# Moving the B/C projection ahead of the output projection in a fused state-space and expert layer

## The diff under test

The B/C projection on TensorE moves from step 18 to step 14, and its copy on ScalarE from step 19 to step 14, ahead of the absolute value. VectorE's two additions of the output projection move from steps 16 and 18 to 17 and 19, and the statistics with the second one. The waits on the shared bank follow the new order: the output projection waits for `prow`, and the logits wait for the second addition.

```diff
@@ ScalarE, front(f, par, q)
-                if q == 19:
+                if q == 14:
                     act.wait_ge(proj_ready, f + 1)
                     nc.scalar.activation(prow[par][:], psF[:], ACT.Identity).then_inc(prow_kept, 1)
-                if q == 14:
                     act.wait_ge(z_done, f + 1)
                     nc.scalar.activation(tmp[:], acc[:], ACT.Abs).then_inc(sf, 1)
@@ VectorE, back(b, q)
-                if q in (16, 18):
+                if q in (17, 19):
                     h = q // 2 - 8
...
-                if q == 18:
+                if q == 19:
                     dve.wait_ge(ao_done, 2 * b + 2)
                     stats(1, cb, b, ao, mv[1], mv_ready[1])
@@ VectorE, after the loop
-            back(NB - 1, 16)
+            back(NB - 1, 17)
             sh_act(0, 0, 2)
-            back(NB - 1, 18)
+            back(NB - 1, 19)
@@ TensorE, front(f, par, q)
-                if q == 18:
+                if q == 14:
                     pe.wait_ge(z_done, f + 1)
-                    if f >= 2:
-                        pe.wait_ge(ao_done, 2 * (f - 1))
                     for c in range(C):
@@ TensorE, back(b, q, do_front)
                     elif do_front:
-                        pe.wait_ge(z_done, b + 3)
+                        pe.wait_ge(prow_kept, b + 3)
@@ TensorE, choose(b)
-                if b < NB - 3:
-                    pe.wait_ge(prow_kept, b + 4)
-                elif b < NB - 1:
+                if b < NB - 1:
                     pe.wait_ge(ao_done, 2 * (b + 2))
```

## What the kernel has to compute

```python
h  = silu(conv4(layernorm(x) @ in_proj.T))            # 512 inner channels
dt_in, B, C = split(h @ x_proj.T)                     # 1, 16, 16 columns
dt = softplus(dt_in @ dt_proj.T + dt_b)
state_t = exp(A * dt_t) * state_{t-1} + B_t * h_t     # 16 states per channel
y_t     = sum_n(state_t * C_t) + D * h_t
ao = silu(y) @ out_proj.T + layernorm(x)              # the residual of this layer
x1 = x + layernorm(ao)
out = x1 + layernorm(shared(layernorm(x1)) + routed(layernorm(x1)))
```

## Where the time went without the edit

| what | before |
|---|---|
| median of 3 runs | 1400.57 us (1397.12 to 1401.09) |
| profiled execution | 1401.09 us, span 1399.3 us |
| busy: PE, VectorE, ScalarE, GpSimd | 1167.4, 1098.0, 794.8, 1070.2 us |
| batch loop on GpSimd | about 45 to 981.5 us |
| GpSimd's weigh (L515), 256 of them | 605.5 us busy; waited 8.8 us for VectorE |
| GpSimd's B*h (L504), 112 of them | 270.4 us busy; waited 43.0 us for the first `bbc`, 30.5 us for VectorE |
| VectorE's scan (L1124), 256 of them | 2281 ns each |
| ScalarE: one decay call (L790, two a step), copy of `prow` (L697), absolute value (L700) | 0.68, 0.57, 1.90 us |
| VectorE: addition of the residual (L1082), statistics (L1040 to L1044) | 0.68, about 1.8 us |

### One profiled run, no edit

One profiled execution on the slowest core, in us unless ns is written; L12 is line 12 of the kernel. 1 busy time (PEld: TensorE's weight loads), 2 busy tenths in 40 slices (PEclk: granted clock), 3 DMA queues, 4 the chain that ended last, 5 costly groups with the idle time before them and its releaser, 6 DMA issues.

```text
span 1399.3 us, 15187 instructions
## 1 busy us (share of the span) xinstructions
PE 1167.4 (83%) x4798; PEld 516.0 (37%) x4799; DVE 1098.0 (78%) x1403; ACT 794.8 (57%) x1379; POOL 1070.2 (76%) x557
## 2 busy tenths in 40 slices
PE   5668677887886986987868688788999999999995
PEld 2212223222331421422323142233545656656663
DVE  4599899999999999999999999799241115776675
ACT  5758478778877877877967695645431111111111
POOL 0479999999999999999999999989023714555553
PEclk9889799999999999999989999899999999999998
DMA  3821210340250131042034015000278522222220
GB/s 109 275 69 47 106 61 1 107 150 1 72 185 1 63 135 61 4 150 106 1 107 136 0 63 190 36 1 32 102 259 300 174 67 75 82 81 80 84 63 15
DMA packets 72067, 127.65 MB, mean 91 GB/s; under 512 B 8759, under 2 KB 48448, under 8 KB 67904
## 3 DMA queue, kind: packets, MB, share of 16 engines
q1 hardware_dynamic: 60432, 103.72, 22.2%
q0 software_dynamic: 7152, 16.81, 3.7%
q10 hardware_dynamic: 4416, 6.29, 1.3%
HBM read 97.79 MB, written 31.76 MB: 93 GB/s over the span
## 4 chain that ended last, share of the span: by engine, by line
PE 39%; POOL 30%; DVE 15%; ACT 8%; issue 6%; DMA 1%; POOLq 0%; DVEq 0%; ACTq 0%; SPq 0%
POOL state L515 20%; PE psX L1683 10%; POOL bx L504 9%; DVE state L1124 8%; PE psX L1618 5%; PE psY L1565 3%; PE psY L1631 3%; PE psY L1700 2%; PE bank L1700 2%; PE bank L1522 2%; ACT psX L790 2%; DVE bx L1112 2%; POOL lt L520 2%; PE bank L1485 2%; DVE acc L1059 1%
## 5 line engine op out<-in xcount | busy, mean ns | idle before, releaser
L515 POOL TENSOR_TENSOR state<-state,cbc 128x1024 f32<-128x1024 f32 x256 | 605.5, 2390 | 8.9 <-DVE state L1124 8.8
L1124 DVE TENSOR_TENSOR_SCAN state<-psX,bx 128x1024 f32<-128x1024 f32 x256 | 579.6, 2281 | 15.8 <-ACT psX L790 9.3
L790 ACT ACTIVATE psX<-dt,aneg 128x511 f32<-128x511 f32 x512 | 330.9, 680 | 152.9 <-DVE state L1124 152.6
L504 POOL TENSOR_TENSOR bx<-xh,bbc 128x1024 f32<-128x1024 f32 x112 | 270.4, 2415 | 73.4 <-DMA bbc<-bc_rows 43.0
L1565 PE MATMUL psY<-state,ident 64*64 64x512 f32 x2048 | 282.4, 640 | 29.7 <-POOL state L515 29.2
L1522 PE MATMUL bank<-prow,ident 128*128 128x512 f32 x288 | 173.0, 685 | 115.3 <-DVE bx L1112 115.1
L1112 DVE TENSOR_TENSOR bx<-xh,bank 128x1024 f32<-128x1024 f32 x144 | 172.7, 1199 | 16.3 <-PE bank L1522 16.0
L1565 PEld LDWEIGHTS psY<-state,ident 64*64 64x64 f32 x2048 | 61.4, 137 | 212.3 <-issue 119.7
L995 ACT ACTIVATE sg<-psX 128x512 f32<-128x512 f32 x39 | 23.3, 597 | 196.9 <-PE psX L1683 191.5
L1522 PEld LDWEIGHTS bank<-prow,ident 128*128 128x128 f32 x288 | 49.5, 203 | 215.7 <-DVE bx L1112 183.9
L585 POOL DMA_INDIRECT ysl<-shared_rows,idx x39 | 40.4, 1037 | 80.4 <-DVE idx L1290 75.5
(11 more groups left out here) (207 smaller groups left out, 1742.2 us busy)
## 6 DMA issues: line engine op xcount, KB each, us to landing
cbc<-bc_rows SPq DMA_DIRECT2D x32, 1024.0 KB, 5.6
bbc<-bc_rows SPq DMA_DIRECT2D x16, 1024.0 KB, 6.4
slot_in<-ao SPq DMA_DIRECT2D x1, 5011.5 KB, 34.9
xsl<-slot_in SPq DMA_DIRECT2D x39, 128.5 KB
xin<-in_x SPq DMA_DIRECT2D x8, 512.0 KB, 4.1
xr<-in_x SPq DMA_DIRECT2D x8, 512.0 KB, 5.1
x_rows<-ao SPq DMA_DIRECT2D x8, 512.0 KB, 2.9
xn_rows<-xr SPq DMA_DIRECT2D x8, 512.0 KB, 3.2
```

Source lines behind the costliest of these rows:

```text
L504: nc.gpsimd.tensor_tensor(bx[q % RB][:], xh[par][:, h * CH:(h + 1) * CH], bbc[:, n // 2].unsqueeze(1).broadcast_to([P, CH, L]), ALU.mult). ...
L515: nc.gpsimd.tensor_tensor(w[:], w[:], cbc[:, n].unsqueeze(1).broadcast_to([P, CH, L]), ALU.mult).then_inc(weighted, 1)
L790: e = nc.scalar.activation(decay[q % RD][:, c, 1:L], dt[par][:, h * CH + c, 1:L], ACT.Exp, scale=aneg[:, h * CH + c, n:n + 1])
L1124: nc.vector.tensor_tensor_scan(st[q % RS][:].rearrange("p c t -> p (c t)"), decay[q % RD].rearrange("p c t -> p (c t)"), bx[q % RB][:].rea ...
```

## A guess before measuring

The prediction took GpSimd to bound the batch loop, with VectorE close behind. A new GpSimd wait of some 0.6 us a batch at state 19, 3.6 us in six batches, gave 1404 us, 1390 to 1425 us in 8 of 10 cases.

## Timing with the edit

Change in run time: +0.61%.

| what | before | after |
|---|---|---|
| median | 1399.66 us (1397.12 to 1401.09, 4 runs) | 1408.01 us (1406.61 to 1409.23, 4 runs) |
| ratio, 95% interval | | 1.0061 (1.0042 to 1.008) |
| profiled execution | 1401.09 us, span 1399.3 us | 1406.39 us, span 1404.6 us |
| last weigh of GpSimd begins | 979.20 us | 984.54 us |
| from there to the end | 420.1 us | 420.1 us |

The account below looks back on a forecast made before the run.

Parts of the forecast that it names:

- GpSimd sets the pace: Batch loop: GpSimd is busy for all 40 us of a 40 us stretch, VectorE for 38.16 us.
- scan 17 comes 2 us late: VectorE, scan 17: its decays are ready near 581.8 us, after the later projection; before, it began at 579.73 us.
- The step that failed: VectorE by scan 19: 2 us of additions and statistics now behind it repay most delay; it ends near 590.7, not 590.0.
- State 19: GpSimd's weighing of state 19, at 590.1 us: it had 0.1 us to spare and now waits some 0.6 us.
- The stall: VectorE's minimum of step 23, 1.35 us elsewhere, once took 8.28 us beside GpSimd's work; if common, 1420 us or more.
- its way to a faster kernel: Both stalls, some 5 us each for GpSimd, vanish and state 19 has no wait: 1391 us; chance of faster 0.2.

## Looking back

### Why the prediction was right in its direction and less than half its size

The forecast was 1404 us, 3.6 us slower, with a range of 1390 to 1425 us; the kernel became 8.4 us slower (1399.66 to 1408.01 us).

**The main cause is time that VectorE idles in each batch, which the waiting ScalarE and TensorE put there.** With the B/C projection in step 14, ScalarE stood still for 2.60 us before the copy of the rows, the decays of scan 17 came late, and VectorE idled 1.59 us for them; on TensorE the row that VectorE multiplies in step 17 stood behind the 3.70 us projection, another 0.73 us. GpSimd then waited 0.8 us at state 19 and 2.25 us before the input of state 24, and the period of a batch went from 113.0 to 116.1 us, as VectorE's idle time in it went from 3.4 to 6.3 us. With ScalarE computing the absolute value first, so that its wait shrank from 2.60 to 0.77 us, the period fell to 114.2 to 115.5 us and the changed kernel took 1400.87 us beside 1403.51 us of the kernel before (ratio 0.9985; as it was, it had 1.0061 and, run again, 1.0045). That shows ScalarE's share, some 1.3 of the 3.1 us. Of VectorE's new order the move of the statistics was run alone, on the kernel before: the periods were 113.2 us in two batches and 115.6 to 116.0 us in three. In the long ones the minimum of step 23 took 3.4 us, behind a GpSimd operation; in the changed kernel it takes 1.20 us, so this loss is not the changed kernel's. TensorE's share and that of the two later additions were not run alone; they are read from the traces.

**That GpSimd sets the pace** was true for the kernel before as a reading (113.01 us busy in 113.01 us), but it hid how near VectorE was (109.6 us busy, 3.4 us idle). In the changed kernel GpSimd has the same 113.1 us of work and 3.1 us of waits. Two runs show that its work alone made the period in neither kernel. With VectorE's two minimum operations left out, GpSimd's work fell to 111.1 us a batch, since its two operations beside them took 2.35 instead of 3.35 us. The changed kernel kept periods of 115.5 to 116.0 us from batch 4 on; the kernel before kept 112.6 to 112.9 us, with VectorE busy for 109.0 us and idle for 3.9 us. The two engines meet in each batch: GpSimd's subtraction is followed by ScalarE's square and VectorE's minimum, and some 100 us later GpSimd needs scan 20 before it can reach the next subtraction. From the start of the minimum to the end of scan 20 VectorE took 101.5 us before (490.59 to 592.1) and 104.7 us after (494.79 to 599.5). That chain had no room. When the statistics were moved behind scan 20 in the changed kernel, GpSimd's waits came in four pieces, 3.0 us together, and the period stayed at 116.1 us.

**That scan 17 comes 2 us late** was right: measured against GpSimd's subtraction it comes 2.3 us late.

**The step that failed** is the next one: that the additions and statistics behind scan 19 pay the delay back, so that 0.6 us remains per batch. State 19 was sized about right, at 0.7 to 1.1 us. But GpSimd's next operation, the input of state 24, waits for scan 20 (its buffer is that of state 20), and scan 20 stands behind the statistics that had been moved: they went from ahead of scan 19 to behind it, which pays nothing back for scan 20. By the measure above scan 19 ended 0.9 us late and scan 20 3.3 us late. It cost another 2.25 us. The sum should have been 3.1 us a batch, 18.6 us in six. The 0.73 us for the spread row were missed as well.

**The stall** went the other way than feared. In the kernel before, the minimum of step 23 took 8.25 and 8.28 us in two of seven batches instead of 1.35 us. The prediction feared more of this, and named as its way to a faster kernel that both vanish: both did vanish, and the kernel was slower all the same. They had made two periods of before 120.1 and 119.0 us. With an ordinary growth these two would have been longer still; instead they shrank by 2.7 and 3.0 us. The four ordinary periods grew by 12.5 us, so the profiled pair differs by 6.9 us over these periods, and by 5.3 us in the span. That the final time came near the forecast is luck in part: a loss that was sized at a fifth of what it is, less a gain that the sum did not hold.

The minimum reads two tensors in SBUF while GpSimd reads SBUF without a pause. In every trace it begins while an operation of GpSimd is running, and but for the stalls its time is what is left of that operation and some 1.1 us of its own. Begun 0.04 to 0.07 us ahead of GpSimd's next operation, near the end of the running one, it took 1.20 us in every trace, and GpSimd's next operation took 3.35 instead of 2.35 us. Begun 0.04 to 0.07 us behind the start of one, it took 3.38 us. But begun 0.18 to 0.23 us ahead of the next one, it took 1.33 to 1.35 us twelve times and 8.25 to 8.28 us four times, over six traces; the start alone does not decide it. The Trainium skill, page "SBUF — State Buffer", section "SBUF: two separate sides", states that the port pair shared by VectorE and GpSimd is an exclusive lock, that a VectorE operation with two SBUF inputs takes it against a GpSimd operation that reads SBUF, and that the one that starts first keeps it for its whole instruction while the other fully blocks. The traces agree with this in the first two outcomes (1.0 us more for GpSimd, 2.2 us more for VectorE) and in the short times of the third. They differ in the four long ones: by that rule the minimum waits for the rest of the running operation, 0.3 us, or for one more of 2.4 us, and here it waited for three more until GpSimd ran out of scanned states; the measurement decides.

This also fits how the times lie: the changed kernel, run twice, stayed within 1406.4 to 1409.2 us, and the kernel before spread over 1396.4 to 1407.8 us in 43 runs. With the absolute value ahead of ScalarE's wait in the changed kernel, the times formed two groups some 5.4 us apart, and the profiled execution of the upper one had one stall. That the stall makes the scatter is argued from this; no execution of the lower group was profiled. Nor is it shown why the changed kernel has no stall in batch 1, where its minimum begins 0.22 us ahead, about as in the kernel before.

### What to carry to other kernels

An engine at 97% beside one at 100% is not spare: list for both, step by step, which operation of the other each needs next, and carry a delay on to the operation after the one that it hits first. When an instruction is moved up on an engine that also feeds the critical one, put the work that is ready ahead of the new wait: here 1.90 us of ready work behind a 2.60 us wait cost 1.3 us a batch. And look in the timeline for short operations that sometimes take several times their usual time; where a change moves them against the other engine, even by 0.2 us, its measured time can hold their coming or going beside its own effect.

### What was not expected of the hardware

With the minimum left out, a VectorE operation on 2 elements a partition in SBUF took 0.14 to 0.40 us where GpSimd's running operation was near its end, 0.7 to 2.4 us where it waited for one, and once 7.20 us. In the long stalls VectorE was let in neither at the end of GpSimd's running operation nor of the next two, but only when GpSimd idled (8.25 us for a 1.2 us operation, in three different kernels, each time with a start 0.18 to 0.22 us ahead of GpSimd's next operation). When VectorE's minimum came inside a GpSimd operation instead, it went in at that operation's end: begun 0.75 us into a 2.35 us operation it took 2.68 us, and begun 0.05 us into one 3.38 us. What sets the stalls apart is open.
